# Row stores and searches widened from 125 to 128 partitions, the first loads of x moved ahead of the last stores, and gathered rounds added in pairs, in a three-layer graph network kernel

## What was changed

The tensors that the row stores read and that the searches' gathers write get 128 partitions in place of 125; `rows` gets 128 x 25 rows, of which the last 75 are never gathered. The features get 128 columns for each half, padded with zeros in what the host lays out, so that the message matmuls write 128 partitions. `edges` moves into temporary memory inside `counts`. `plan` lets the number of added rounds grow only by two or more, or up to the end of a gathered tile. In layer 2 the first three tiles of x are loaded ahead of the stores of rows, `turn_h` of the tile before a gathered one moves from matmul 16 to matmul 9, and the next one-hot tile `hot_g` is made inside `norm`, ahead of its wait for the square root, in place of after the tile's `add_bias`. The place of each gathered tile in the order of tiles stays as it was in all three layers; of the places of the rounds, the first that a layer asks for moves: in layer 1 from one round at the end of the second dense tile to two rounds within the third, and in layer 2 likewise. The diff, with the hunks that only rename views left out:

```diff
--- before.py
+++ after.py
@@ -62,7 +62,9 @@
         most = ROUNDS * (tile + 1) if half % 2 else ROUNDS * tile + ROUNDS - 1
         if half % 2 == 0 and before and before % ROUNDS == 0:
             most = before
-        before = max(before, min(most, due(layer, half)))
+        can = max(before, min(most, due(layer, half)))
+        if can - before > 1 or can % ROUNDS == 0:
+            before = can
         added.append(before)
     assert before == ALL_ROUNDS, (layer, added)
     return added
@@ -174,14 +176,15 @@
         counts_all = sb("counts", [128, ND * PITCH], F16)
         counts_mem = counts_all[0:NP, :]
         counts = counts_mem.rearrange("p (t g) -> p t g", g=PITCH)
-        messages = sb("messages", [NP, NT, 2 * D], F16)
-
-        features = sb("features", [128, NT, KT * NP], F32)
+
+        messages_all = sb("messages", [128, NT, 2 * D], F16)
+        messages = messages_all[0:NP, :, :]
+
+        features = sb("features", [128, NT, KT * 128], F32)
         hot_mem = sb("hot", [128, 2 * (128 + NP) * CW], F16)
         hot = hot_mem[:, :].rearrange("p (r n) -> p r n", r=2)
         early = sb("early", [128, 2208], F16)
         ring = sb("ring", [128, RING, 2 * D], F16)
-        edges = sb("edges", [128, NS, 2 * ROUNDS], I32)
         rows_of = sb("rows_of", [128, NS * ROUNDS], I32)
         place_g = sb("place_g", [128, NS * ROUNDS], F16)
         hot_g = sb("hot_g", [128, PARTS, 32], F16)
@@ -189,8 +192,8 @@
         ws = sb("ws", [128, KT, D], F32)
         ident = sb("ident", [128, 128], F32)
         bias_t = sb("bias_t", [128, LAYERS, KT], F32)
-        win_all = sb("win", [NP, 3 * WIN], F32)
-        win_w, win_s, win_j = (win_all[:, WIN * q:WIN * q + WIN] for q in range(3))
+        win_all = sb("win", [128, 3 * WIN], F32)
+        win_w, win_s, win_j = (win_all[0:NP, WIN * q:WIN * q + WIN] for q in range(3))
         h_mem = sb("h", [128, 2 * D], F32)
         degree = sb("degree", [NP, NT], F32)
         inv_deg = sb("inv_deg", [NP, NT], F32)
...
@@ -234,14 +237,15 @@
         row_g, start_g = strip(6, 1, wide_tmp_i), strip(7, 1, wide_tmp_i)
         five_p, start_b, start_e = strip(8, NS, wide_tmp_i), strip(9, NS, wide_tmp_i), strip(10, NS, wide_tmp_i)
         junk_g = wide_16[:, 2 * (B0 + 1190):2 * (B0 + 1190) + NS * ROUNDS].rearrange("p (j n) -> p j n", j=NGATHER)
+        edges = wide_tmp_i[:, B3 + 1340:B3 + 1340 + NS * 2 * ROUNDS].rearrange("p (g k) -> p g k", k=2 * ROUNDS)
         tile_g = wide_tmp[:, B3 + 1230:B3 + 1230 + NS * ROUNDS].rearrange("p (g k) -> p g k", k=ROUNDS)
         y, source_tile = (tmp[:, B0 + 1250 + WIN * q:B0 + 1250 + WIN * q + WIN] for q in range(2))
-        found_i = area(B1, 5, HEAD, tmp_i)
+        found_i = area(B1, 5, HEAD, wide_tmp_i)
         rows_b = tmp_i[:, B1:B1 + ROWS]
         key_j = wide_16[:, 2 * (B1 + 1160):2 * (B1 + 1160) + NP]
         hot_d = wide_16[:, 2 * (B1 + 1230):2 * (B1 + 1230) + G5 * NP].rearrange("p (g j) -> p g j", j=G5)
-        win_flat = area(B2, 5, 2 * WIN, tmp_i)
-        win = win_flat.rearrange("p k (n two) -> p k n two", two=2)
+        win_flat = area(B2, 5, 2 * WIN, wide_tmp_i)
+        win = win_flat[0:NP, :, :].rearrange("p k (n two) -> p k n two", two=2)
         keys = area(B3, 6, WIN).rearrange("p (r q) n -> p r q n", r=2)
         rows_a = tmp_i[:, B3 + 800:B3 + 800 + ROWS]
 
@@ -282,13 +286,13 @@
         def msg_of(layer, pos):
 
             s = NT * layer
-            return [own[s % 2], agg[0], agg[2], own[(s + 1) % 2], agg[1]][pos % 5][0:NP, 0:D]
+            return [own[s % 2], agg[0], agg[2], own[(s + 1) % 2], agg[1]][pos % 5][:, 0:D]
 
         def mix_of(pos):
             return (mix, turn[1])[pos % 2][0:NP, 0:D]
 
         def halves(slot):
-            return slot[:, 0:KT * NP].rearrange("p (k n) -> p k n", k=KT)
+            return slot.rearrange("p (k n) -> p k n", k=KT)
 
         def features_of(tile):
             return features[:, tile, :]
...
@@ -375,8 +379,8 @@
 
                 after(sp, msg_ok, poses[0] - XT_AHEAD)
                 sp.dma_start(features[:, poses[0]:poses[-1] + 1, :],
-                             xt[:, KT * NP * poses[0]:KT * NP * (poses[-1] + 1)].rearrange(
-                                 "p (t n) -> p t n", n=KT * NP)).then_inc(xt_in[group], 16)
+                             xt[:, KT * 128 * poses[0]:KT * 128 * (poses[-1] + 1)].rearrange(
+                                 "p (t n) -> p t n", n=KT * 128)).then_inc(xt_in[group], 16)
             sp.dma_start(ws[:, :, :], self_w[0]).then_inc(ws_in, 16)
             sp.dma_start(bias_t[:, :, :], bias_cols).then_inc(bias_in, 16)
 
@@ -384,7 +388,7 @@
 
                 for first, last in ROW_GROUPS:
                     sp.wait_ge(lo_ok, NT * layer + last)
-                    sp.dma_start(rows.rearrange("(p t) f -> p t f", t=NT)[:, first:last, :], messages[:, first:last, :]
+                    sp.dma_start(rows.rearrange("(p t) f -> p t f", t=NT)[:, first:last, :], messages_all[:, first:last, :]
                                  ).then_inc(rows_stored, 16)
 
             def load_x(pos):
@@ -411,10 +415,10 @@
             sp.dma_start(bias_row, bias[LAYERS - 1:LAYERS, :].broadcast_to([NP, D])).then_inc(bias_row_in, 16)
             sp.wait_ge(agg_ok, 2 * NT)
             sp.dma_start(ws[:, :, :], self_w[2]).then_inc(ws_in, 16)
-            store_rows(2)
             sp.wait_ge(w1_ok, 4)
             for pos in range(SLOTS):
                 load_x(pos)
+            store_rows(2)
             for pos in range(NT):
                 if pos + SLOTS < NT:
                     load_x(pos + SLOTS)
@@ -482,7 +486,7 @@
                 get_edges(group)
             get_window(2)
             nc.gpsimd.indirect_dma_start(
-                out=win_w, out_offset=None, in_=ew.rearrange("(n a) -> n a", a=1),
+                out=win_all[:, 0:WIN], out_offset=None, in_=ew.rearrange("(n a) -> n a", a=1),
                 in_offset=bass.IndirectOffsetOnAxis(ap=start_i[:, 0:1], axis=0),
                 bounds_check=E, oob_is_err=False).then_inc(win_w_in, 16)
             pool.wait_ge(rows_of_ok, 1)
@@ -641,7 +645,7 @@
                 after(pe, read, base + pos - 1)
                 tile = ORDERS[layer][pos]
                 for k in range(KT):
-                    ins = nc.tensor.matmul(own_of(layer, pos)[0:NP, 0:D], halves(features_of(tile))[:, k, :],
+                    ins = nc.tensor.matmul(own_of(layer, pos)[0:NP, 0:D], halves(features_of(tile))[:, k, 0:NP],
                                            ws[:, k, :], start=(k == 0), stop=(k == KT - 1))
                 return ins
 
@@ -691,7 +695,7 @@
                     elif gathers(2, pos - 1):
                         if q == 2:
                             mix_h(pos - 3)
-                        if q == 16:
+                        if q == 9:
                             turn_h(2, pos - 2)
                     elif gathers(2, pos - 2):
                         if q in (4, 16):
@@ -810,13 +814,13 @@
 
         @block.scalar
         def _(act):
-            act.dma_start(heads_i, heads.rearrange("(a r) -> a r", a=1).broadcast_to([NP, HEADS])
+            act.dma_start(heads_i, heads.rearrange("(a r) -> a r", a=1).broadcast_to([128, HEADS])
                           ).then_inc(heads_in, 16)
             act.dma_start(wn[:, 1, :], neigh_w[0][:, 1, :]).then_inc(wn_in, 16)
 
             def hi_of(layer, pos):
                 act.wait_ge(msg_ok, NT * layer + pos + 1)
-                nc.scalar.activation(messages[:, pos, 0:D], msg_of(layer, pos), ACT.Copy, scale=SCALE
+                nc.scalar.activation(messages_all[:, pos, 0:D], msg_of(layer, pos), ACT.Copy, scale=SCALE
                                      ).then_inc(hi_ok, 1)
 
             def keep_keys(o):
@@ -851,7 +855,7 @@
             def keep_h(layer, pos):
                 act.wait_ge(h_turned, NT * layer + pos + 1)
                 for k in range(KT):
-                    ins = nc.scalar.activation(halves(features_of(ORDERS[layer][pos]))[:, k, :],
+                    ins = nc.scalar.activation(halves(features_of(ORDERS[layer][pos]))[:, k, 0:NP],
                                                turn[0][:, k * NP:(k + 1) * NP], ACT.Relu,
                                                bias=bias_t[:, layer, k:k + 1])
                 ins.then_inc(ht_kept, 1)
@@ -995,8 +999,8 @@
 
             def low(layer, pos):
                 dve.wait_ge(hi_ok, NT * layer + pos + 1)
-                v.scalar_tensor_tensor(out=messages[:, pos, D:2 * D], in0=msg_of(layer, pos), scalar=SCALE,
-                                       in1=messages[:, pos, 0:D], op0=ALU.mult, op1=ALU.subtract).then_inc(lo_ok, 1)
+                v.scalar_tensor_tensor(out=messages_all[:, pos, D:2 * D], in0=msg_of(layer, pos), scalar=SCALE,
+                                       in1=messages_all[:, pos, 0:D], op0=ALU.mult, op1=ALU.subtract).then_inc(lo_ok, 1)
 
             def find_row(o):
                 t = SETS[o]
...
@@ -1282,10 +1286,12 @@
```

(29 more changed lines are left out.)

## The computation

```python
# x (3125, 256) f32; src, dst (53125,) int32, sorted by dst, every node has a self loop
# edge_weight (53125,); W_self, W_neigh (3, 256, 256); bias (3, 256)
deg = segment_sum(ones, dst)
inv_deg = where(deg > 0, 1 / max(deg, 1), 0)[:, None]
h = x
for l in range(3):
    agg = segment_sum(h[src], dst, 3125) * inv_deg
    h = h @ W_self[l] + agg @ W_neigh[l] + bias[l]
    if l < 2:
        h = relu(h)
x = layernorm(x + h)
W = zeros((256, 256)).at[src, dst].set(edge_weight)   # src is the row, dst the column
x = layernorm(x + x @ W)                              # out-of-range places are dropped
```

## The kernel as it stood

| what | value |
|---|---|
| time, median of 3 runs | 662.41 us |
| the profiled execution's own time | 661.93 us |
| span of the profile | 660.0 us |
| mean granted TensorE clock | 0.965 of full speed |
| TensorE busy | 596.6 us (90%), 3305 matmuls |
| VectorE busy | 418.7 us (63%) |
| ScalarE busy | 224.0 us (34%) |
| GpSimd busy | 363.2 us (55%) |
| chain that ended last | PE 70%, issue 9%, DMA 8%, POOL 5%, DVE 5%, ACT 2% |
| queue q0 (the gathers) | 40.77 MB, 21.8% of 16 DMA engines |
| queue q1 (loads and stores of SyncE) | 21.20 MB, 9.9% of 16 DMA engines |

### One profiled run, no edit

How to read it: one execution, slowest core, us unless ns; L and a number is a source line. 1 busy time by engine, 2 the same in 40 slices (tenths; PEclk the granted TensorE clock), 3 DMA queues, 4 the chain that set the end, 5 groups by cost and what they waited for, 6 DMA issues and landing times.

```text
span 660.0 us, 9540 instructions
## 1 busy us (share of the span) xinstructions
PE 596.6 (90%) x3305; PEld 366.0 (55%) x3305; DVE 418.7 (63%) x1050; ACT 224.0 (34%) x582; POOL 363.2 (55%) x351
## 2 busy tenths in 40 slices
PE   5999999999999999499889999999588989899981
PEld 4766667666666676244445554685244545455540
DVE  3789987786767567548764655651436657566673
ACT  2546665665654332122213201142023223231110
POOL 5476778777676200477877775100675767564200
PEclk9999999999999999889989999999689999899995
DMA  5641233333232113233233332023343345342310
GB/s 155 165 144 52 80 93 104 89 89 96 80 97 83 39 57 133 86 96 88 82 97 96 102 101 76 26 97 113 109 123 118 114 118 149 105 133 83 92 32 20
DMA packets 28981, 62.89 MB, mean 95 GB/s; under 512 B 7166, under 2 KB 16395, under 8 KB 28928
## 3 DMA queue, kind: packets, MB, share of 16 engines
q0 software_dynamic: 16336, 40.77, 21.8%
q1 hardware_dynamic: 12318, 21.20, 9.9%
q10 hardware_dynamic: 274, 0.25, 0.2%
HBM read 49.38 MB, written 12.80 MB: 94 GB/s over the span
## 4 chain that ended last, share of the span: by engine, by line
PE 70%; issue 9%; DMA 8%; POOL 5%; DVE 5%; ACT 2%; POOLq 0%; ACTq 0%
PE agg L678 38%; PE own L644 8%; POOL ring L498 5%; PE agg L563 5%; DMA rows<-messages 4%; PE own L563 4%; PE turn L596 4%; PE agg L660 3%; PE mix L596 3%; PE turn L609 2%; DMA ring<-rows,rows_of 2%; PE turn L617 1%; PE mix L617 1%; DMA wn<-w_neigh 1%; ACT range_junk L866 1%
## 5 line engine op out<-in xcount | busy, mean ns | idle before, releaser
L498 POOL DMA_INDIRECT ring<-rows,rows_of x300 | 319.2, 1064 | 224.4 <-DMA rows<-messages 98.2
L678 PE MATMUL agg<-messages,counts 125*128 125x512 f16 x1500 | 410.0, 387 | 1.0 <-DVE messages L998 0.9
L678 PEld LDWEIGHTS agg<-messages,counts 125*128 125x128 f16 x1500 | 142.9, 99 | 143.1 <-issue 17.7
L854 ACT ACTIVATE features<-turn,bias_t 128x125 f32<-128x125 f32 x100 | 31.1, 363 | 147.6 <-PE turn L609 147.6
L644 PE MATMUL own<-ws,features 128*125 128x256 f32 x300 | 79.8, 388 | 0.0
L1133 DVE TENSOR_REDUCE h<-agg 125x256 f32<-125x512 f32 x50 | 34.6, 691 | 61.6 <-PE agg L678 56.2
L1099 DVE TENSOR_TENSOR hot<-early 128x896 f16<-128x896 f16 (+1 forms) x80 | 53.6, 670 | 31.1 <-PE mix L596 30.4
L596 PE MATMUL turn<-hot 128*128 128x125 f16 x260 | 65.3, 259 | 3.8 <-DVE hot L1104 2.6
L644 PEld LDWEIGHTS own<-ws,features 128*125 128x125 f32 x300 | 55.9, 190 | 15.2 <-issue 4.2
L1104 DVE TENSOR_TENSOR hot<-early 128x375 f16<-128x375 f16 (+1 forms) x160 | 61.5, 427 | 0.0
L925 ACT ACTIVATE small<-small 125x1 f32<-125x1 f32 x50 | 14.7, 294 | 131.3 <-DVE small L1288 131.0
(11 more groups left out here) (155 smaller groups left out, 561.7 us busy)
## 6 DMA issues: line engine op xcount, KB each, us to landing
ring<-rows,rows_of POOLq DMA_INDIRECT x300
rows<-messages SPq DMA_DIRECT2D x6, 750.0 KB
out<-hot SPq DMA_DIRECT2D x25, 125.0 KB
hot<-x SPq DMA_DIRECT2D x16, 125.0 KB
features<-xt SPq DMA_DIRECT2D x5, 375.0 KB, 3.5
rows<-messages SPq DMA_DIRECT2D x3, 625.0 KB
rows<-messages SPq DMA_DIRECT2D x3, 500.0 KB
rows<-messages SPq DMA_DIRECT2D x3, 375.0 KB
```

The lines of the kernel that those rows point to most:

```text
L498: nc.gpsimd.indirect_dma_start(out=ring[:, n % RING, :], out_offset=None, in_=rows, in_offset=bass.IndirectOffsetOnAxis(ap=rows_of[:, ROUN ...
L678: ins = nc.tensor.matmul(agg_of(layer, pos)[:, :], counts[:, d, NP * of:NP * of + 128], messages[:, of, :], start=(q == 0), stop=(q == NT ...
```

## On the chip

Faster: a run takes 4.5% less time than it did.

The changed kernel takes 632.71 us, the median of 4 runs (630.72 to 633.09), against 661.87 us for the kernel before in 4 runs (661.2 to 663.97). The ratio is 0.9548, with a 95% interval of 0.9518 to 0.9578: 29.2 us less, where 34 us less were forecast. The profiled execution took 633.09 us, with a span of 631.2 us.

What follows compares the result with a forecast made beforehand. TensorE was taken to bound the kernel nearly everywhere, losing time early in layers 1 and 2 behind slow row stores. 12 + 13 + 6 + 3 = 34 us off 662.4 gave 628 us, range 618 to 643 us.

Steps and rivals of the forecast that it cites:

- The step that a store from 125 partitions uses four or five DMA engines, and one from 128 nearly all: Row stores of layers 1 and 2: with 128 partitions the last lands about 3 us after issue, gathers start 10 us earlier.
- The first stretches of layers 1 and 2: 262 to 290 and 456 to 485 us, 82 matmuls each: 16 us needed, not 28 and 29, giving 12 and 13 us.
- That x had to go ahead of the stores for this: Layer 2: its 13 us gain needs x loaded before the stores, since the turn waits 10.0 us for VectorE's tile.
- Saving 6 us of the other waits for gathered rows: TensorE's waits for gathers besides the longest, 18.7 - 9.3 = 9.4 us: 6 us of these counted as saved.
- pairs with a ring of three rounds make GpSimd wait more: Adding rounds in pairs asks later but for two at once; GpSimd waits more, so the waits weren't counted in full.
- In layer 0, which the forecast left as it was: Layer 0 was forecast to stay, as was the tail; no gain or loss was counted there.
- 3 us for the earlier one-hot tile and turn of layer 2: Layer 2: making one-hot tiles and turns earlier was to save 3 us more.

## Review

### Why the prediction was right, and where its terms were off

**What set the outcome.** The kernel became faster, by 29 us, because the stores of the message rows go from 128 partitions and not 125. With 125 partitions the first gather of a layer began 13.6 us after the last message half was there; with 128 it began after 2.5 us. The changed kernel with the stores alone put back to 125 partitions took 656.9 us and not 632.7: 24.2 us hang on that one width. The 128 partitions alone, with none of the reordering, took 635.1 us against 662.7, so 27.6 us of the gain; that run has the wider messages and searches too.

**The step that a store from 125 partitions uses four or five DMA engines, and one from 128 nearly all,** was right. The forecast read it from a DMA share of 24% at 91 GB/s, which is 3.8 engines; that stretch began at 230 us, and the stores only at 241 us. In every microsecond from 244 to 261 us the share was 0.30 to 0.37, or about five engines, and with 128 partitions it reached 0.99 at 415 GB/s, where 125 had moved 129 GB/s. Sending the same 125 partitions as 112 and 13 took 631.2 us, so it isn't the 128 that matters but how a transfer's partitions divide. The Trainium skill, in "DMA: Bandwidth & Descriptors", section "Why a DMA increments its semaphore by 16 and not by 1", states that a transfer is spread over the largest number of engines up to 16 that divides the slowest dimension of its source and of its destination; by that rule 125 gives 5, 13 gives 13, and 112 and 128 give 16. The shares and times of these runs agree with it; other widths were not run.

**The first stretches of layers 1 and 2, forecast at 12 and 13 us.** Each stretch of 28 and 29 us, in which TensorE did 82 matmuls, was to shrink to 16 us. The mechanism and about the size were right. In the 41.5 us after the last message of layer 1, TensorE did 207 matmuls and not 143, which at its pace of 0.20 us is 64 x 0.20 = 13 us; in the 40.5 us of layer 2, 203 and not 129, 74 x 0.20 = 15 us. The granted clock, 0.88 and 0.83 in these stretches before, while TensorE stood and waited, was 1.00 after. The whole of layer 1 became 10.9 us shorter, so of the 13 us about 2 were lost again after its first stretch. With the 128 partitions alone layer 1 became 11.9 us shorter and layer 2 14.5 us.

**That x had to go ahead of the stores for this** was wrong. With x behind the stores the changed kernel took 632.3 us, and VectorE's wait for x was 3.7 us where it had been 14.6 us. The late x was a second effect of slow stores on a shared queue. With slow stores, x ahead of them was not run alone.

**Saving 6 us of the other waits for gathered rows,** 9.4 us without the longest, was the step that failed. All waits for gathered rows fell only from 18.7 to 16.3 us, although the longest, 9.3 us, went, so the others grew from 9.4 us. The forecast knew that pairs with a ring of three rounds make GpSimd wait more, and only left 3.4 of these 9.4 us uncounted for it. With the rounds allowed one at a time the same kernel takes 624.6 us, so pairs cost 8.1 us, and the waits are 7.2 us. In layer 0, which the forecast left as it was, GpSimd stood 7.92 us ahead of a full ring until TensorE had added three rounds at once, and TensorE then waited 3.94 us for the last round. The three kernels with single rounds and wide stores end layer 0 at 232.2 to 233.2 us, the four with pairs at 236.2 to 237.7 us, and the kernel before at 234.7 us: the pairs make this layer about 4 us longer, the width about 2 us shorter.

**3 us for the earlier one-hot tile and turn of layer 2** was too small by far. Both together are worth 10.5 us by the medians and 8.3 us by the spans (635.1 us without them and with single rounds, 624.6 us with them; the place of x, which differs too, makes nothing). The turn is worth nothing (624.7 us with it at its old place). The one-hot tile is: with it late, TensorE stood four times, 7.6 us in all, before the first round of a gathered tile, at waits that the profile gives as "issue" and not as a wait for VectorE, though TensorE started 0.1 us after VectorE's tile was done. After one of these waits the granted clock was 0.94 over 30 us, where it was 1.00 with the tile early; so the waits cost more than the 7.6 us. These rows were to be seen in the kernel before (7.7 us in four places) and were not put into the sum.

So 34 us were forecast and 29 us came. Against the kernel before as timed beside these runs (662.7 us) the parts are 27.6 us for the width, 10.5 us for the one-hot tile and minus 8.1 us for the pairs, 30.0 us in all. The forecast had 31 us for what the width and the waits give (12 + 13 + 6) and 3 us for the edits of layer 2. The two errors, too small a price on the pairs and too small a gain from the one-hot tile, had opposite signs and about the same size. The main cause was foreseen, but that the total came within 5 us is in part luck.

### What to carry to other kernels

Look at the DMA share, microsecond by microsecond, while one large transfer is all that moves. If it stands still near a simple fraction of 16 engines, as here at 0.31, look at what divides the number of partitions, and try padding it to 128 or splitting the transfer, as 112 and 13. In a ring between a producer and an in-order consumer, a rule that takes only two or more entries at once can keep all three full, and the producer stands: check that the last entries still come in time. And an idle time of TensorE in front of a one-hot product that the profile calls "issue" can be a wait for VectorE: an operand that depends only on old data is made in the shadow of a wait that VectorE has anyway.

### What the hardware showed that was not expected

The same 125 partitions stored as twelve transfers landed far sooner than as six: the first gather came 2.7 us after the last message half and not 13.6 us, and SyncE needed 17.68 us for the twelve issues against 17.18 us for the six (waits for the messages included), so the extra issues cost next to nothing. And the issues behind the slow stores on the same queue took longer: SyncE's two issues after the stores of layer 1, the load of neighbour weights and of the bias row, took 1.67 and 3.52 us before and 0.44 and 0.40 us after:

```profile
258.55 1.67 SPq L409 DMA_DIRECT2D wn<-w_neigh  x1
260.26 3.52 SPq L411 DMA_DIRECT2D early<-bias  x1
```

in the kernel before, and after:

```profile
261.23 0.44 SPq L413 DMA_DIRECT2D wn<-w_neigh  x1
261.71 0.40 SPq L415 DMA_DIRECT2D early<-bias  x1
```
